# Block transposes of x by VectorE in place of TensorE transposes in a squeeze-and-gate kernel

### Which function is being tuned?

```python
h = jnp.einsum('bdc,cid->bci', x, W1) + b1[None]
h = (h - m1[None]) * (g1[None] * jax.lax.rsqrt(v1 + EPS)[None]) + be1[None]
h = jax.nn.relu(h)
y = jnp.einsum('bci,cdi->bcd', h, W2) + b2[None]
y = (y - m2[None]) * (g2[None] * jax.lax.rsqrt(v2 + EPS)[None]) + be2[None]
w = jax.nn.sigmoid(jnp.transpose(y, (0, 2, 1)))
```

### What does the change do?

x of a tile is loaded in blocks of 32 rows by 32 values of d, so that block (p, q) of the rows and d lands with the places of the two blocks exchanged. VectorE then transposes 32 x 32 blocks in place, two instructions for each of four pieces of a tile, and the slot holds d on the partitions. TensorE reads x from the slot itself. The TensorE transposes of x, their two PSUM banks' use, the copies by ScalarE and the `turned` buffers are gone. VectorE turns the next tile after the adds of groups 6, 9, 12 and 15 of the present one. A slot is loaded again when the last product of its tile is done; the four pieces of tile 0 are issued ahead of the weight lots. SyncE's loops over chunks are unrolled.

```diff
+    Q = P // PIECES
+    CUT = 2
+    TURN_AFTER = (6, 9, 12, 15)
...
             def load_x(half, j, t, p):
-                n = P // PIECES
-                row = (half * TILES + t) * P
-                sp.dma_start(x_tile(half, t)[:, p * n:(p + 1) * n, :],
-                             x[row:row + P, bass.ds(j * P + p * n, n), :]).then_inc(x_loaded[t], 16)
+                row = (half * TILES + t) * P + p * Q
+                for q in (0, 2, 1, 3):
+                    sp.dma_start(x_tile(half, t)[q * Q:(q + 1) * Q, p * Q:(p + 1) * Q, :],
+                                 x[row:row + Q, bass.ds(j * P + q * Q, Q), :]).then_inc(x_loaded[t][p], 16)
...
-                with sp.Fori(0, LAST_J) as j:
+                for j in range(LAST_J):
                     for q in range(RAW):
                         load_lot(half, 0, j + 1, q)
-                    sp.wait_ge(turn_made, turns(half, j, 0, LAST_G))
+                    sp.wait_ge(group_made, products(half, 0, j, 0, LAST_G))
                     for p in range(PIECES):
                         load_x(half, j + 1, 0, p)
+                    for p in range(PIECES):
                         load_lot(half, 0, j + 1, RAW + p)
...
-            def squeeze_tile(half, j, t, turn_next, between):
+            def squeeze_tile(half, j, t, between):
+                pe.wait_ge(x_turned, turned(half, j, t))
                 for g in range(GROUPS):
-                    if g < LAST_G:
-                        turn(half, j, t, g + 1)
-                    else:
-                        turn_next()
-                    pe.wait_ge(turn_copied, turns(half, j, t, g))
...
                     for c in range(GC):
                         mm = nc.tensor.matmul(mm_bank[g % MM_BANKS][:, c * P:(c + 1) * P],
-                                              wt_c[:, g * GC + c, :], turned[g % 2][:, c, :],
+                                              wt_c[:, g * GC + c, :], x_tile(half, t)[:, :, g * GC + c],
                                               start=True, stop=True)
...
-            def copy_turned(half, j, t, g):
-                act.wait_ge(turn_made, turns(half, j, t, g))
-                nc.scalar.activation(turned[g % 2][:, :, :].rearrange("p c b -> p (c b)"),
-                                     turn_bank[g % 2][:, :], ACT.Copy).then_inc(turn_copied, 1)
...
+            def turn(half, j, t, p):
+                dve.wait_ge(x_loaded[t][p], (16 * PIECES) * j + 16 * PIECES * (CHUNKS * half + 1))
+                for n in range(CUT):
+                    block = x_tile(half, t)[:, p * Q:(p + 1) * Q, bass.ts(n, C // CUT)].rearrange("p d c -> p c d")
+                    nc.vector.transpose(block, block).then_inc(x_turned, 1)
+
+            def turn_after(half, j, t, g):
+                if g in TURN_AFTER:
+                    turn(half, j, t, TURN_AFTER.index(g))
...
             dve.sem_inc(group_taken, MM_BANKS)
+            for p in range(PIECES):
+                turn(0, 0, 0, p)
...
                         add_group(half, 0, t, g, shift1_of(g))
...
+                        turn_after(half, t, LAST_T - t, g)
                 with dve.Fori(1, LAST_J) as j:
                     for t in range(TILES):
                         for g in range(GROUPS):
                             add_group(half, j, t, g, so_far(t, g))
+                            turn_after(half, j + t, LAST_T - t, g)
...
                 for t in range(TILES):
                     for g in range(GROUPS):
                         add_group(half, LAST_J, t, g, so_far(t, g))
+                        if t < LAST_T:
+                            turn_after(half, LAST_J, LAST_T, g)
...
-                for t in range(TILES):
-                    output_tile(half, LAST_J, t, False)
+                output_tile(half, LAST_J, 0, False)
+                output_tile(half, LAST_J, LAST_T, False, half < HALVES - 1)
```

More of the change, by code:

```diff
@@ L65, in squeeze_expand_gate_kernel @@
         slots = [sb(f"slot{s}", [P, P, C]) for s in range(TILES)]
-        turned = [sb(f"turned{s}", [P, GC, P]) for s in range(2)]
         raw = [sb(f"raw{s}", [P, LOT * GC, P]) for s in range(RAW)]
@@ L87, in squeeze_expand_gate_kernel @@
         mm_bank = psum[0:MM_BANKS]
-        turn_bank = psum[4:6]
         prep_bank1, spread_bank1 = [psum[6]], [psum[7]]
@@ L104, in squeeze_expand_gate_kernel @@
         bn2_ready = sem("bn2_ready")
-        x_loaded = [sem(f"x_loaded{t}") for t in range(TILES)]
+        x_loaded = [[sem(f"x_loaded{t}_{p}") for p in range(PIECES)] for t in range(TILES)]
+        x_turned = sem("x_turned")
         raw_loaded = [sem(f"raw_loaded{s}") for s in range(RAW)]
         raw_scaled = sem("raw_scaled")
-        turn_made = sem("turn_made")
-        turn_copied = sem("turn_copied")
         prep_made = sem("prep_made")
@@ L135, in products, with turned @@
             return (TILES * GROUPS) * j + (N_PHASE * (2 * half + phase) + t * GROUPS + g + 1)
-        def turns(half, j, t, g):
-            return (TILES * GROUPS) * j + (N_PHASE * half + t * GROUPS + g + 1)
+        def turned(half, j, t):
+            return (CUT * PIECES * TILES) * j + CUT * PIECES * (CHUNKS * TILES * half + t + 1)
         def items(half, phase, j, g):
@@ L193, in _ @@
             for half in range(HALVES):
-                with sp.Fori(0, LAST_J) as j:
+                for j in range(LAST_J):
                     for q in range(RAW):
                         load_lot(half, 0, j + 1, q)
-                    sp.wait_ge(turn_made, turns(half, j, 0, LAST_G))
+                    sp.wait_ge(group_made, products(half, 0, j, 0, LAST_G))
                     for p in range(PIECES):
                         load_x(half, j + 1, 0, p)
+                    for p in range(PIECES):
                         load_lot(half, 0, j + 1, RAW + p)
-                    sp.wait_ge(turn_made, turns(half, j, LAST_T, LAST_G))
+                    sp.wait_ge(group_made, products(half, 0, j, LAST_T, LAST_G))
                     for p in range(PIECES):
                         load_x(half, j + 1, LAST_T, p)
-                with sp.Fori(0, CHUNKS) as k:
+                for k in range(CHUNKS):
                     for q in range(LOTS):
@@ L248, in _ @@
         def _(pe):
[L249 to L258, removed]
             def prep(half, phase, j, g, banks):
@@ L326, in squeeze_chunk @@
                 def squeeze_chunk(j, rest_of_first):
-                    squeeze_tile(half, j, 0, lambda: turn(half, j, LAST_T, 0), rest_of_first)
-                    squeeze_tile(half, j, LAST_T, lambda: turn(half, j + 1, 0, 0),
-                                 lambda g: prep(half, 0, j + 1, g, prep_bank1))
+                    squeeze_tile(half, j, 0, rest_of_first)
+                    squeeze_tile(half, j, LAST_T, lambda g: prep(half, 0, j + 1, g, prep_bank1))
                 def rest_of_first(g):
@@ L333, in rest_of_first @@
                         prep(half, 0, 0, g + AHEAD, prep_bank0)
-                if half == 0:
-                    turn(half, 0, 0, 0)
                 squeeze_chunk(0, rest_of_first)
@@ L347, in _ @@
                     tr.then_inc(bn_turned, 1)
-                squeeze_tile(half, LAST_J, 0, lambda: turn(half, LAST_J, LAST_T, 0), nothing)
+                squeeze_tile(half, LAST_J, 0, nothing)
                 def first_of_phase2(g):
@@ L355, in first_of_phase2 @@
                     spread_shifts(half, 0, g, spread_bank1)
-                squeeze_tile(half, LAST_J, LAST_T, nothing, first_of_phase2)
+                squeeze_tile(half, LAST_J, LAST_T, first_of_phase2)
                 with pe.Fori(0, LAST_J) as k:
@@ L371, in first_of_next_half @@
                         prep(half + 1, 0, 0, g, prep_bank2)
[L372 to L376, removed]
                 expand_tile(half, LAST_J, LAST_T, first_of_next_half)
@@ L412, in sigmoid, with squeeze_tile @@
                 nc.scalar.activation(part, part, ACT.Sigmoid).then_inc(sigm_done, 1)
-            def turned_tile(half, j, t, turned_next, between):
+            def squeeze_tile(between):
                 for g in range(GROUPS):
[L416 to L419, removed]
                     between(g)
@@ L457, in _, with squeeze_chunk @@
             for half in range(HALVES):
-                def turned_chunk(j, rest_of_first, first=False):
-                    turned_tile(half, j, 0, lambda: copy_turned(half, j, LAST_T, 0), rest_of_first)
+                def squeeze_chunk(j, rest_of_first, first=False):
+                    squeeze_tile(rest_of_first)
                     def next_of_phase1(g):
@@ L468, in next_of_phase1 @@
                             store(half - 1, LAST_J, LAST_T, (g - LAST_G) // 2 + PIECES - 1)
-                    turned_tile(half, j, LAST_T, lambda: copy_turned(half, j + 1, 0, 0), next_of_phase1)
+                    squeeze_tile(next_of_phase1)
                 def rest_of_first(g):
@@ L473, in rest_of_first @@
                         copy_prep(half, 0, 0, g + AHEAD, prep_bank0)
-                if half == 0:
```

(17 more changed lines are left out.)

### Where does the old version spend its time?

One profiled execution on the slowest core, in us unless ns is written; L12 is line 12 of the kernel. 1 busy time (PEld: TensorE's weight loads), 2 busy tenths in 40 slices (PEclk: granted clock), 3 DMA queues, 4 the chain that ended last, 5 costly groups with the idle time before them and its releaser, 6 DMA issues.

```text
span 795.6 us, 17574 instructions
## 1 busy us (share of the span) xinstructions
PE 756.6 (95%) x6404; PEld 750.1 (94%) x6404; DVE 449.6 (57%) x684; ACT 461.9 (58%) x678; POOL 243.7 (31%) x134
## 2 busy tenths in 40 slices
PE   2999999999999989999999999999999998999993
PEld 2999999999999989999999999999999998999993
DVE  1348533434567767777643344344346776787872
ACT  2555455465777647575755545645577755565652
POOL 2443321321333151606033304231132405060300
PEclk9999999999999999999999999999999999999997
DMA  9996966786342788989997997686653358898677
GB/s 317 278 303 207 311 210 217 224 290 231 98 133 81 246 277 292 321 299 325 396 383 261 337 358 237 203 295 222 231 182 106 107 168 260 310 316 312 219 325 310
DMA packets 153602, 202.85 MB, mean 255 GB/s; under 512 B 4496, under 2 KB 137168, under 8 KB 137168
## 3 DMA queue, kind: packets, MB, share of 16 engines
q1 hardware_dynamic: 144096, 134.95, 53.4%
q10 hardware_dynamic: 9456, 67.21, 21.3%
HBM read 135.04 MB, written 67.11 MB: 254 GB/s over the span
## 4 chain that ended last, share of the span: by engine, by line
PE 81%; DMA 12%; POOL 2%; issue 2%; DVE 1%; ACT 1%; ACTq 0%; POOLq 0%; SPq 0%
PE bank L294 28%; PE bank L308 20%; PE bank L256 18%; PE bank L267 12%; DMA raw<-L_rec_W 8%; POOL raw L231 2%; PE bank L277 2%; DMA out<-slot 2%; DMA slot<-r_x 2%; DMA h<-L_rec_be 1%; ACT spread L412 0%; ACT slot L412 0%; POOLq L53 0%; ACTq L435 0%; DVE spread L557 0%
## 5 line engine op out<-in xcount | busy, mean ns | idle before, releaser
L294 PE MATMUL bank<-turned,wt 128*128 128x128 f32 x2048 | 271.8, 276 | 0.4 <-ACT turned L394 0.4
L294 PEld LDWEIGHTS bank<-turned,wt 128*128 128x128 f32 x2048 | 259.0, 197 | 1.1 <-ACT turned L394 0.9
L399 ACT ACTIVATE wt<-bank 128x512 f32<-128x512 f32 x256 | 153.4, 602 | 180.0 <-PE bank L267 173.7
L308 PE MATMUL bank<-wt,h 128*128 128x128 f32 x2048 | 247.9, 276 | 0.0
L308 PEld LDWEIGHTS bank<-wt,h 128*128 128x128 f32 x2048 | 238.6, 193 | 1.7 <-issue 0.2
L527 DVE TENSOR_TENSOR h<-bank,h 128x512 f32<-128x512 f32 x192 | 132.9, 692 | 177.6 <-PE bank L294 177.6
L394 ACT ACTIVATE turned<-bank 128x512 f32<-128x512 f32 x256 | 152.6, 597 | 85.3 <-PE bank L256 83.4
L231 POOL TENSOR_TENSOR raw<-raw,s1t 128x1024 f32<-128x1024 f32 x64 | 121.8, 1919 | 256.3 <-DMA raw<-L_rec_W 245.3
L231 POOL TENSOR_TENSOR raw<-raw,s2t 128x1024 f32<-128x1024 f32 x64 | 121.2, 1904 | 250.0 <-DMA raw<-L_rec_W 249.9
L256 PE MATMUL bank<-ident,slot 128*128 128x128 f32 x1024 | 191.9, 310 | 0.6 <-DMA slot<-r_x 0.6
L557 DVE TENSOR_TENSOR slot<-bank,spread 128x512 f32<-128x512 f32 x224 | 154.8, 691 | 65.2 <-PE bank L308 65.0
(11 more groups left out here) (43 smaller groups left out, 27.5 us busy)
## 6 DMA issues: line engine op xcount, KB each, us to landing
slot<-r_x SPq DMA_DIRECT2D x64, 1024.0 KB, 8.1
raw<-L_rec_W SPq DMA_DIRECT2D x128, 512.0 KB, 6.8
out<-slot ACTq DMA_DIRECT2D x56, 1024.0 KB, 7.5
out<-spread ACTq DMA_DIRECT2D x8, 1024.0 KB, 6.6
spread<-L_rec_b SPq DMA_DIRECT2D x4, 32.0 KB, 6.0
spread<-L_rec_g SPq DMA_DIRECT2D x4, 32.0 KB, 5.7
spread<-L_rec_be SPq DMA_DIRECT2D x4, 32.0 KB, 5.3
spread<-L_rec_m SPq DMA_DIRECT2D x4, 32.0 KB, 4.9
```

The costliest lines, as they stand in the source:

```text
L294: mm = nc.tensor.matmul(mm_bank[g % MM_BANKS][:, c * P:(c + 1) * P], wt_c[:, g * GC + c, :], turned[g % 2][:, c, :], start=True, stop=True)
L308: mm = nc.tensor.matmul(mm_bank[g % MM_BANKS][:, c * P:(c + 1) * P], h[:, g * GC + c, t * P:(t + 1) * P], wt_c[:, g * GC + c, :], start=Tr ...
L399: nc.scalar.activation(wt[:, g * BANK:(g + 1) * BANK], banks[g % len(banks)][:, :], ACT.Copy).then_inc(prep_copied, 1)
```

### What were the times without the change?

| what | value |
|---|---|
| time, median of 3 runs | 794.7 us |
| the profiled execution's own span | 795.6 us |
| TensorE busy (matmuls) | 756.6 us, 95% |
| VectorE busy | 449.6 us, 57% |
| ScalarE busy | 461.9 us, 58% |
| GpSimd busy | 243.7 us, 31% |
| chain that ended last: TensorE, DMA | 81%, 12% |
| moved by DMA | 202.85 MB, mean 255 GB/s |
| mean granted TensorE clock | 0.989 |

### Did it help?

Run time went up by 25.4%.

The kernel takes 996.47 us (median of 4 runs, 995.45 to 999.51) against 795.27 us for the kernel before (4 runs, 793.75 to 797.31): a ratio of 1.2536, 95% interval 1.2505 to 1.2566. It is 25% slower.

The account below looks back on a forecast made before the run. It took VectorE to set tile 0, and TensorE plus a stop tile 1, of the squeeze. 794.7 - 65 (removal) + 23 (20 strided products, 3 waits) gave about 752 us, between 727 and 792.

Parts of the forecast that it names:

- The strided read by the product: Products streaming x at a 256-byte stride: a pass slows from 111 to about 147 ns, some 40 us return, 20 counted.
- The transpose by VectorE: VectorE's eight 1024-element transposes a tile: estimated at 1.2 us each, so VectorE needs 20.7 us and sets tile 0.
- forecast of a slower end: Strided VectorE transpose at half rate, 2.3 us: a chunk 61 us, the kernel near 835 us; slower given 0.13.
- loads in blocks: Loads of x cut to 32 partitions may arrive late, for some 10 to 25 us; named as a risk.
- The stop between tiles: After tile 1 the next tile waits for the last add and last two transposes, about 3.5 us: 24.8 us.
- VectorE's waits at the start and between halves: VectorE waiting for x at the start and between halves: about 3 us added to the kernel.
- The gain from the removal: Squeeze groups without TensorE's x transposes: a chunk takes 46.5 us, 7.8 less; all chunks together 65 us off.

### Why was the prediction wrong?

I forecast 752 us and a gain; the kernel takes 996 us. The main cause is that TensorE's products now read x with 256 bytes between one value and the next: a pass of 128 columns takes 219 ns in place of 111. Put into the kernel before by itself (beside it only three waits changed, and TensorE never idled before a product), that stride cost 212.6 us (1005.9 against 793.3 us). That is more than the whole slowdown, but it is not the only cost that matters: the changed kernel with dense products, which read neighbouring values, still took 899.9 us.

- **The strided read by the product was the step that failed.** I took the pass to slow from 111 to about 147 ns at worst, the pace of the TensorE transposes of x, which load the same strided data as weights, and counted 20 us, half of some 40. (All 2,048 passes at 36 ns more are 74 us; 40 is about what the 1,024 of tiles 1 give, where I had TensorE set the pace.) The cost of a strided operand that is loaded as weights was carried over to one that is streamed through TensorE, the moving operand. Measured, the pass went to 219 ns: 2,048 x 108 ns is 221 us. In a kernel that tried strides side by side, the pass was slow from 4 values (16 bytes) on, and as fast as ever at 2.
- **The transpose by VectorE was mis-sized.** I estimated 1.2 us; it took 2.2. A contiguous one does take 1.24 us; the stride on both sides made it 2.27. My forecast of a slower end had named a half-rate transpose at 2.3 us, so the size was among the possibilities, but its 835 us fell short: with dense products and these transposes the kernel took 899.9 us. VectorE then sets every turning tile, busy for 26 to 27 us in 31 to 35, as that forecast had it; but a chunk of two tiles takes 65 us and not 61, for VectorE waits 4 to 8 us for TensorE's first groups after each stop, where I had counted 1. How much the loads in blocks add to it was not measured.
- **The stop between tiles was right in kind.** After a tile 1 TensorE waits for the last add and the last two transposes: I said 3.5 us, and it was 4.3 to 5 (12 in the first chunk). After a tile 0 it was about 7.5 us. In the changed kernel TensorE stood still for 110 us in front of products that waited for a transpose.
- **VectorE's waits at the start and between halves were put too low.** I counted 3 us for them; the first product came 12.4 us later (30.3 against 17.9 us) and the first expand phase, in whose last tile VectorE makes the next half's first transposes, grew by 12.2. With transposes cut to 128x32 values the first product came at 23.3 us, and with dense products and whole loads as well at 16.6.
- **The gain from the removal was not reached, and the run that comes near it does so by luck.** The x transposes and their 150 us of TensorE time did go. I forecast 65 us off the kernel, with VectorE's transposes setting tile 0. The kernel with dense products, transposes of 128x32 values and whole loads took 736.3 us, 62 less than the kernel before beside it (798.5 us), but it makes hardly any transposes, and its TensorE waits for weights instead (53.5 us in all, against 12.9 in the kernel before).
- **The loads in blocks were named, but too small.** I put late loads at 10 to 25 us. In the kernel as changed the DMA has 7% of the chain that ended last (12% in the kernel before), for TensorE and VectorE are slower still. In the kernel stripped of the stride and the transposes, loads in blocks cost 107 us (843.7 against 736.3 us): the DMA engines were full at 259 GB/s, against 352 with whole loads.

The costs overlap and do not add: from the changed kernel, dense products give back 97 us, small transposes 66, both 153, and whole loads after that another 107. What stays open is how the 107 us of the loads split between the smaller transfer, the fewer partitions and the four times as many issues, and how much of it the kernel as changed pays: whole loads were not put back alone.

### What carries over to other kernels?

Before an operand is moved to a strided place to save a copy, look in the trace for the same stride read by the same kind of operand; here a strided weight load said little about a strided moving operand (147 ns a pass against 219), while a strided copy by VectorE and a strided transpose slowed alike (1.8 times). Here a stride of 16 bytes or more doubled every product, and the transposes and copies that were removed had paid for a contiguous layout that all later readers used. When one engine's work is given to another, work out the new engine's full load for each stage with a price measured in that very layout, and look at the granted clock after each new stop: here TensorE restarted at 0.50.

### What did the runs show of the hardware?

- A pass over 128 fp32 columns is 0.91 us for eight at strides of 1 and 2 values, 1.37 at 3 and 1.75 to 1.86 from 4 to 64. As a weight load a stride of 64 values had cost far less: in the kernel before, the transposes of x came every 147 ns, those of the contiguous weights every 111.
- The strided pass hardly depends on the granted clock: 218 ns at 0.50 and 220 at 1.00, where eight dense ones go from 1.70 to 0.89 us.
- A VectorE transpose of 1024 values takes 1.24 us in fp32 and 1.23 in bf16, and 2.27 us with a stride of 256 bytes on both sides; a copy goes from 0.77 to 1.41 us with the same stride.
